# Skip products as transposes and a reordered output product in the first stage of a two-layer kernel

## The edit

The skip products get `is_transpose=True`. In the output product all passes with y_hi are issued after a wait for y_hi, and the four with y_lo come last, after the wait for y_lo. In the last chunk seven matmuls whose result nobody reads are issued into `g_bank` ahead of the wait for y_hi.

```diff
                     for f in range(KI):
                         pe.matmul(out[:, f * P:(f + 1) * P], skip(t)[:, f * P:(f + 1) * P], ident[:, :],
-                                  start=f == 0, stop=False, skip_group_check=True)
+                                  start=f == 0, stop=False, is_transpose=True, skip_group_check=True)
...
                     pe.matmul(out, ident[:, :], a[:, t, :], start=True, stop=False, skip_group_check=True)
+                    if t == NT - 1:
+                        keep_clock(pe, g_bank[:, :], u_hi[:, 0, :], 7)
+                    pe.wait_ge(sems["y_hi"], t + 1)
+                    pe.wait_ge(sems["w_lo"], len(PIECES))
+                    cut = [slice(WOUT + k * HID, WOUT + (k + 1) * HID) for k in range(KI)]
+                    for k, wc in enumerate(cut):
+                        for w_ in (w_hi, w_lo):
+                            pe.matmul(out, y_hi[:, k, :], w_[:, wc], start=False, stop=False, skip_group_check=True)
                     pe.wait_ge(sems["y_lo"], t + 1)
-                    pe.wait_ge(sems["w_lo"], len(PIECES))
-                    for k in range(KI):
-                        wc = slice(WOUT + k * HID, WOUT + (k + 1) * HID)
-                        ins = three_pass(pe, out, y_hi[:, k, :], y_lo[:, k, :], w_hi[:, wc], w_lo[:, wc],
-                                         False, k == KI - 1)
+                    for k, wc in enumerate(cut):
+                        ins = pe.matmul(out, y_lo[:, k, :], w_hi[:, wc], start=False, stop=k == KI - 1,
+                                        skip_group_check=True)
                     ins.then_inc(sems["v_full"], 1)
```

## What the kernel has to compute

```python
y = ssd_chunked(x, dA, B, C, CHUNK)      # within a chunk, and from the state
y = y + x * D[None, None, :, None]       # the skip
y = y.reshape(b, s, D_INNER)             # D_INNER = 512
y = y * jax.nn.silu(z_flat)
return u + jnp.einsum('bse,de->bsd', y, out_proj_w)
```

## The kernel as it stood

| | before |
|---|---|
| median of 3 runs | 248.63 us |
| profiled execution, its own time | 250.51 us |
| its span (slowest core, 4) | 248.8 us |
| spans of the 8 cores | 245.2 to 248.8 us |
| granted TensorE clock of the cores | 0.981 to 1.000 |
| PE busy in the span | 228.6 us (92%) |
| DVE, ACT, POOL busy | 169.8, 156.0, 138.3 us |
| granted clock from 39 to 68 us, core 4 | 1.00 |

### Profiler output for the unedited kernel

How to read it: one execution, slowest core, us unless ns; L and a number is a source line. 1 busy time by engine, 2 the same in 40 slices (tenths; PEclk the granted TensorE clock), 3 DMA queues, 4 the chain that set the end, 5 groups by cost and what they waited for, 6 DMA issues and landing times.

```text
span 248.8 us, 4325 instructions; the slowest of 8 cores (245.2 to 248.8 us)
## 1 busy us (share of the span) xinstructions
PE 228.6 (92%) x1524; PEld 188.6 (76%) x1524; DVE 169.8 (68%) x364; ACT 156.0 (63%) x305; POOL 138.3 (56%) x176
## 2 busy tenths in 40 slices
PE   7699999997899999999898999989999699999992
PEld 7697878886576576667586554668999599999991
DVE  3667599878678888877475332482548876775785
ACT  7636887535636887875247988846686176468440
POOL 6134873636508777767850545576655265785502
PEclk9979999999999999999999999999999979999997
DMA  6888300000000000007993000000006424360001
GB/s 123 261 310 276 123 3 0 0 3 0 0 0 3 1 0 0 1 3 227 279 344 164 3 0 4 0 3 3 0 3 253 156 99 146 126 236 0 3 1 42
DMA packets 3333, 19.88 MB, mean 80 GB/s; under 512 B 1008, under 2 KB 1264, under 8 KB 2032
## 3 DMA queue, kind: packets, MB, share of 16 engines
q1 hardware_dynamic: 3312, 19.61, 23.7%
HBM read 19.34 MB, written 0.26 MB: 79 GB/s over the span
## 4 chain that ended last, share of the span: by engine, by line
PE 57%; DVE 18%; ACT 13%; issue 4%; POOL 4%; DMA 3%; SPq 0%; POOLq 0%; ACTq 0%; DVEq 0%
PE ffn_bank L83 8%; PE ffn_bank L84 7%; PE ffn_bank L85 7%; PE attn_bank L83 5%; PE attn_bank L85 4%; PE attn_bank L84 4%; PE attn_bank L1230 3%; PE attn_bank L1212 3%; DMA attn_staged<-w 3%; ACT ffn_h_hi L1438 2%; ACT ffn_relu L1424 2%; PE attn_bank L96 2%; DVE ffn_pair L526 2%; ACT ffn_square L1428 1%; DVE ffn_relu L1515 1%
## 5 line engine op out<-in xcount | busy, mean ns | idle before, releaser
L85 PE MATMUL ffn_bank<-ffn_xT_hi,all_w_lo 128*128 128x256 f32 (+2 forms) x136 | 39.5, 291 | 0.0
L342 POOL TENSOR_TENSOR all_w_lo<-all_w,third_w_hi 128x512 fp32r<-128x512 f32 x16 | 22.5, 1448 | 14.7 <-ACT third_w_hi L338 14.7
L342 POOL TENSOR_TENSOR all_w_lo<-all_w,ffn_w_hi 128x512 fp32r<-128x512 f32 x16 | 22.1, 1413 | 13.2 <-ACT ffn_w_hi L338 13.2
L477 ACT ACTIVATE ffn_h_hi<-ffn_h 128x512 fp32r<-128x512 f32 x15 | 9.5, 632 | 27.3 <-DVE ffn_h L571 27.3
L85 PEld LDWEIGHTS ffn_bank<-ffn_xT_hi,all_w_lo 128*128 128x128 f32 (+1 forms) x136 | 26.0, 192 | 0.5
L1387 POOL TENSOR_TENSOR ffn_h_lo<-ffn_h,ffn_h_hi 128x512 fp32r<-128x512 f32 x14 | 18.2, 1297 | 6.6 <-ACT ffn_h_hi L1438 6.6
L83 PE MATMUL ffn_bank<-ffn_xT_hi,ffn_w_hi 128*128 128x256 f32 x64 | 19.0, 296 | 2.3 <-DVE ffn_h L571 2.3
L982 POOL TENSOR_TENSOR attn_at<-attn_at,attn_tri 128x256 f32<-128x256 f32 (+1 forms) x12 | 10.9, 918 | 17.4 <-ACT attn_at L1041 17.4
L84 PE MATMUL ffn_bank<-ffn_xT_lo,ffn_w_hi 128*128 128x256 f32 x64 | 18.7, 292 | 0.0
L574 DVE TENSOR_TENSOR ffn_h_lo<-ffn_h,ffn_h_hi 128x512 fp32r<-128x512 f32 x15 | 11.2, 744 | 10.5 <-ACT ffn_h_hi L477 10.5
L83 PE MATMUL ffn_bank<-ffn_xT_hi,third_w_hi 128*128 128x256 f32 x64 | 18.0, 281 | 0.0
(11 more groups left out here) (390 smaller groups left out, 767.1 us busy)
## 6 DMA issues: line engine op xcount, KB each, us to landing
all_w<-w SPq DMA_DIRECT2D x8, 1536.0 KB, 8.5
all_w<-w SPq DMA_DIRECT2D x1, 3216.0 KB, 20.8
attn_staged<-w SPq DMA_DIRECT2D x3, 512.0 KB, 9.0
all_w<-w SPq DMA_DIRECT2D x1, 1024.0 KB, 21.2
all_x<-x SPq DMA_DIRECT2D x2, 256.0 KB, 3.4
attn_staged<-w SPq DMA_DIRECT2D x1, 280.0 KB, 7.0
out<-all_x SPq DMA_DIRECT2D x2, 128.0 KB, 1.7
all_carry<-carry SPq DMA_DIRECT2D x1, 0.5 KB, 11.2
```

The lines of the kernel that those rows point to most:

```text
L85: return pe.matmul(out, w_lo, x_hi, start=False, stop=stop, skip_group_check=True)
L342: return eng.tensor_tensor(self.lo[:, at, cols], self.staged[:, at, cols], self.hi[e % len(self.hi)][:, cols], ALU.subtract)
```

## Timing with the edit

New time over old: 0.994, so faster.

The kernel took 246.73 us (median of 5 runs, 246.49 to 247.18) against 248.14 us for the kernel before on the same chip (median of 5). The ratio is 0.994 with a 95% interval of 0.9918 to 0.9961: about 1.4 us faster, clear of noise and far inside 2%. Medians and ratios leave disturbed executions out of the comparison.

The account below looks back on a forecast made before the run. Chunks 0 and 3 were taken as bound by DVE, 1 and 2 by PE. DVE's own 1.65 us after the last y_lo starts limits the gain to about 1.7 us: 248.6 - 1.7 = 246.9 us, range 245.6 to 248.6.

Parts of the forecast that it names:

- Skip products from 0.89 to 0.45 us a chunk: Each chunk's four skip products as transposes take some 0.45 us instead of 0.89, so PE sheds 0.45 us per chunk.
- Order of the passes: Eight of an output product's twelve passes, 0.12 us each, fit into the 1 us of y_lo in the last chunk.
- Seven dummy matmuls at the last wait stay hidden: At PE's last wait dummies cost 1.7 us, run to about 0.8 us past y_hi, and stay hidden behind DVE's work.
- How much earlier the first three output products end: Output products of the first three chunks end about 1.2, 1.6 and 1.9 us earlier.
- DVE bounds from then on, and the last y_lo comes 1.5 to 1.9 us earlier: After the third output product DVE's in-order work bounds, pulling y_lo of the last chunk forward by 1.5 to 1.9 us.
- The rival, a fall of the clock: Next stage: less PE work halves the granted clock; 4 us of it add 2 us; 250.5 us, no separate chance.
- Splits on POOL that hold up DVE: Next stage: POOL splits collide with DVE anew, counted within the slower case of 250.5 us; no separate size or chance.

## Looking back

### Why the prediction was right, and which term of it was too large

The forecast was 246.9 us, 1.7 us below before, and the measurement 246.73, 1.41 us below the kernel before timed beside it. The direction, the place and the kind of gain were as forecast; the terms of the sum were not all. That the absolute number came within 0.2 us is partly luck: the forecast started from 248.6 us and took 1.7 off, the kernel before measured beside the change was 248.14 and 1.41 came off, and the two differences cancel in part.

In what follows y_hi and y_lo are the rounded high part of y and the rest, which ACT and DVE make for each of the four chunks of tokens. PE multiplies them by the output weights: eight passes with y_hi and four with y_lo make one chunk's output product. The skip products are the four products of a chunk by the identity that add D times x, and the from-state product is PE's part of y that comes from the state carried over from the chunk before.

**The main cause.** The first stage ends 1.40 us earlier, since PE delivers its first two output products earlier (0.95 and 1.42 us) and everything behind them hangs on those. From the first from-state product to y_lo of the last chunk the kernel before took 18.38 us. With the skip products as transposes alone it was 0.46 us less, with the new order of the passes alone 0.54, with both 1.40. The parts add up to 1.00. The other 0.40 us lie in the first output product. The transposes alone bring it no time, as PE comes to its wait earlier only to wait for y_lo. The order alone brings it 0.54 us, and then PE, still in its y_hi passes 0.57 us after y_lo is ready, is the last to come. With both PE does 0.9 us less ahead of these passes (two chunks' skip products), y_lo is last again by 0.30 us, and the product is done 0.95 us earlier.

**Skip products from 0.89 to 0.45 us a chunk: right.** They take 0.44 us, four records instead of eight. The Trainium skill, "TensorE: Matmul & The Clock Gate", Part 4, gives some 275 ns for a 128x128 transpose in the context of a kernel and says that access latency is most of it. The records here agree with that length (273 to 279 ns on average), but they follow each other every 0.11 us, and that pace is what the sum needs.

**Order of the passes: right for the first chunk, no gain in the last, and not for the reason given alone.** The forecast put the eight early passes into the 1 us of the last y_lo, found the last product 2.1 us earlier, and let DVE's own work set the end, so that this gave no more than y_lo itself. The last product did end 2.10 us earlier (its successor on PE starts 18.85 us after the first from-state product instead of 20.95). With the transposes and the new order in the first chunk alone, the way to the last y_lo was the same 12.7 us as in the full change, and on the cores whose clock stood the way from there to the next block was the same 8.01 us: the order in the last chunk wins no time by itself. But DVE's work was not all that stood behind PE. With the change DVE turned to the last product 0.20 us sooner after y_lo than before, and this was lost again at POOL, whose small steps for the norms' moments then stood end to end; DVE took up their result 4.43 us after y_lo's start in both kernels.

**Seven dummy matmuls at the last wait stay hidden: right.** Without them the kernel took 246.68 us, with them 246.73. They ran to 0.45 us past y_hi and not the 0.8 us of the forecast, and the first of them started without a gap, 0.24 us behind the start of the product before it. With fourteen the kernel took 247.76 us, DVE waited 0.98 us for PE, and 0.87 us reached the next block. That shows both the slack and its end.

**How much earlier the first three output products end: 1.2, 1.6 and 1.9 us forecast, 0.95, 1.42 and 1.85 measured.** The term that was too large is the first one. Before, this product took 1.53 us from its wait for y_lo to PE's next work (46.59 to 48.12 us). The forecast gave what remains of it, the four passes with y_lo, 0.12 us each, 0.48 us in all, as if PE had been running; but they follow a wait of 0.30 us and take 0.58 us to the start of PE's next work (44.10 to 44.68). Their wait ends no earlier than before, 5.99 us after the first from-state product in both kernels, and 1.53 less 0.58 is the 0.95. So 0.10 us of the miss is the pace of these passes, and the other 0.15 us can only be an earlier end of the wait that did not come; the forecast does not say where it had it from. The transposes did start y_lo of the first chunk 0.11 us sooner, but it took 1.64 us instead of 1.52 beside POOL's splits and ended at the same place, 5.93 and 5.94 us after the first from-state product.

**DVE bounds from then on, and the last y_lo comes 1.5 to 1.9 us earlier: DVE does, but y_lo came 1.40 us earlier.** DVE's work of the last chunk begins with the product of et and the from-state part, and for that it waited 1.17 us on PE's from-state product, which starts when the second output product ends. So the gain of the second product (1.42 us), and not that of the third (1.85), is handed on to y_lo of the last chunk, and from there unchanged to the next block (1.40) and to the end. So what the sum of the forecast had at 1.7 us was 1.40.

**The rival, a fall of the clock: it did not come in the full change, but it is real, at another place.** The forecast feared it in the next stage because PE has less to do. With the transposes alone PE stood idle 2.05 us ahead of the last product, and on five of eight cores it then ran at a granted clock of 0.50 for some 3.4 us, which lengthened the way to the next block by 0.7 to 1.1 us and left 0.9991 of the time (0.9975 to 1.0008). With the transposes and seven dummies in that gap no core fell. In the full change the new order keeps the gap at 1.0 us even without dummies, and the clock stood at 1.00. So the order in the last chunk is worth something: as a guard of the clock, and not as time saved on the path. Splits on POOL that hold up DVE, which the rival named beside the clock, may be seen in the 0.12 us by which the first y_lo grew.

What stays open: the time of the transposes with dummies (0.9994, 0.9977 to 1.0011) is not told apart from that without them (0.9991), so what the clock's fall costs is shown by the traces, core by core, and not by the median. Each kernel's clock was read on eight cores of one profiled execution.

### What to carry to other kernels

Two small cuts can be worth more together than the sum of both, if one brings an engine to its wait earlier and the other lets it pass; try them together before one is dropped for bringing nothing. Follow a gain to the point where the next engine last waited for this one: the gain handed on is the one at that point, and what is won behind it is slack. Look at every engine there: the last to come can be one that does little, as POOL with its small steps here. When work is taken off an engine ahead of a wait, its idle time at the wait grows, and the clock behind that gap has to be looked at on every core, not only on the slowest.

### What the runs showed of the hardware that was not expected

- PE's clock was not a matter of yes or no at one length of gap. With 2.03 to 2.05 us of idle time at the same place the granted clock fell to 0.50 on 9 of 16 cores (two kernels), and stood on the other 7. With 1.59 us before the change it fell on none of 8.
- The first pass after a wait costs more than the pace: the four passes with y_lo took 0.58 us, from the start of the first to the start of PE's next work, after 0.30 us of idle time (44.10 to 44.68), and 0.48 us where PE was running (56.49 to 56.96).
- DVE's subtraction for y_lo, 0.68 us in chunks 1 and 2, took 1.52 us in chunk 0 before and 1.64 after. At that time POOL was in three splits back to back (after, core 7, POOL timeline, one at a time):

```profile
40.93 1.33 POOL L1891 TENSOR_TENSOR all_w_lo<-all_w,all_w_hi 128x512 fp32r<-128x512 f32 x1 [3.77 <-ACT all_w_hi L1943]
42.21 1.29 POOL L1891 TENSOR_TENSOR all_w_lo<-all_w,all_w_hi 128x512 fp32r<-128x512 f32 x1
43.45 1.74 POOL L1891 TENSOR_TENSOR all_w_lo<-all_w,all_w_hi 128x512 fp32r<-128x512 f32 x1
```

  The y_lo that started at 42.41 ended at 44.05, 0.55 us after the second split's end, and the third split took 1.74 us where its neighbours took 1.3. Right behind it, with POOL still busy, the sum of a PSUM bank and an SBUF tile (L2160) took its usual 0.68 us, and the product of two SBUF tiles (L2165) 1.05 instead of 0.69. The Trainium skill, "SBUF — State Buffer", "SBUF: two separate sides", says that a DVE operation with two SBUF inputs and a GpSimd operation that reads SBUF exclude each other for the whole instruction. The trace agrees: in both kernels (core 4 before, core 7 after) the y_lo of the first chunk, this product and the y_lo of the last chunk (0.98 and 1.00 us) each ended 0.54 to 0.55 us after the end of the split that was running when it started. It would also explain why the y_lo that started 0.11 us sooner ended no sooner. No run here moved the splits, so it is not shown by experiment.
